# Spreading the gates of the second mixture of experts straight from SBUF rows

## The edit

The store of the second mixture's rows and the two broadcast reads are replaced by seven transfers. Each reads one row of `wT`, which is 1 KB on one partition of SBUF, 128 times, and writes it to the 128 partitions of `w_bc`. Each has a semaphore of its own, and each product waits for its own row. The first mixture keeps its way through memory.

```diff
-        w_bc_loaded = [sem(f"w_bc_loaded{n}") for n in range(len(W_BC_PARTS))]
+        w_bc_loaded = [sem(f"w_bc_loaded{n}") for n in range(E - 1)]
@@ the SyncE program
             sp.wait_ge(wT_read, 2)
-            sp.dma_start(w_rows[1][:, :], wT[0:E, :]).then_inc(w_stored, 16)
-            sp.wait_ge(w_stored, 32)
-            for n, (e0, e1) in enumerate(W_BC_PARTS):
-                rows = w_rows[1][e0:e1, :].unsqueeze(0).to_broadcast([P, e1 - e0, TOK])
-                sp.dma_start(w_bc[:, e0:e1, :], rows).then_inc(w_bc_loaded[n], 16)
+            for q in range(1, E):
+                sp.dma_start(w_bc[:, q - 1, :], wT[q - 1:q, :].unsqueeze(1).to_broadcast([1, P, TOK])).then_inc(w_bc_loaded[q - 1], 16)
@@ VectorE, combine(q)
-                for n, (e0, _) in enumerate(W_BC_PARTS):
-                    if e0 == q - 1:
-                        dve.wait_ge(w_bc_loaded[n], 16)
+                dve.wait_ge(w_bc_loaded[q - 1], 16)
                 dve.scalar_tensor_tensor(weighted[q - 1][:, :], y_bank(q)[:, 0:TOK], bias2(q), w_bc[:, q - 1, :],
                                          ALU.add, ALU.mult).then_inc(y_read, 1)
```

## The program it belongs to

```python
def _L0_ffn_ref(x, Wr1, br1, Wr2, br2, Ws1, bs1, Ws2, bs2, We1, be1, We2, be2):   # E = 8, K = 2, I = 512
    xf = x.reshape(-1, Cc)
    gates = jax.nn.softmax(jax.nn.relu(xf @ Wr1 + br1) @ Wr2 + br2, axis=-1)
    tg, ti = jax.lax.top_k(gates, K)
    tg = jax.nn.softmax(tg / K, axis=-1)
    out = jax.nn.silu(xf @ Ws1 + bs1) @ Ws2 + bs2
    for e in range(E):
        h = jax.nn.silu(xf @ We1[e] + be1[e]) @ We2[e] + be2[e]
        w = jnp.sum(tg * (ti == e), axis=-1)
        out = out + w[:, None] * h

x = x + 0.5 * _L0_ffn_ref(_layernorm(x), ...)     # first mixture
x = x + _L0_attn_ref(_layernorm(x), ...)          # state space
x = x + 0.5 * _L0_ffn_ref(_layernorm(x), ...)     # second mixture: the change is here
x = x + 0.5 * _L1_ffn_ref(_layernorm(x), ...)     # channel mixing
x = x + _L1_attn_ref(_layernorm(x), ...)          # splats
x = x + 0.5 * _L1_ffn_ref(_layernorm(x), ...)     # channel mixing
```

## Baseline

| what | value |
|---|---|
| median of 3 runs (lowest to highest) | 105.84 us (105.51 to 107.81) |
| the profiled execution's own time | 104.88 us |
| its span (slowest core; all cores) | 102.8 us (101.4 to 102.8) |
| PE busy, share of span | 94.3 us, 92% |
| DVE busy | 74.5 us, 72% |
| ACT busy | 70.3 us, 68% |
| POOL busy | 14.5 us, 14% |
| chain that ended last: PE, DVE, DMA | 56%, 19%, 11% |
| mean granted TensorE clock, all cores | 0.996 to 1.000 |

### One profiled run, no edit

One profiled execution on the slowest core, in us unless ns is written; L12 is line 12 of the kernel. 1 busy time (PEld: TensorE's weight loads), 2 busy tenths in 40 slices (PEclk: granted clock), 3 DMA queues, 4 the chain that ended last, 5 costly groups with the idle time before them and its releaser, 6 DMA issues.

```text
span 102.8 us, 2092 instructions; the slowest of 8 cores (101.4 to 102.8 us)
## 1 busy us (share of the span) xinstructions
PE 94.3 (92%) x716; PEld 87.7 (85%) x716; DVE 74.5 (72%) x256; ACT 70.3 (68%) x150; POOL 14.5 (14%) x28
## 2 busy tenths in 40 slices
PE   5989976999999999999979999999999999998890
PEld 5878865999999999789858999999999979886680
DVE  4654957559967999937683799986999594854852
ACT  4463539999577993779663749967777546968650
POOL 1000000002900000029910000000455400000000
PEclk9999999999999999999999999999999999999999
DMA  2999999970300000000000000007200000000001
GB/s 68 168 315 314 258 253 344 410 293 30 148 8 0 6 0 0 0 0 6 0 0 0 0 3 0 6 3 249 108 0 0 6 3 0 0 0 0 6 0 51
DMA packets 2634, 7.87 MB, mean 77 GB/s; under 512 B 304, under 2 KB 832, under 8 KB 2496
## 3 DMA queue, kind: packets, MB, share of 16 engines
q1 hardware_dynamic: 2624, 7.73, 24.3%
HBM read 7.59 MB, written 0.15 MB: 75 GB/s over the span
## 4 chain that ended last, share of the span: by engine, by line
PE 56%; DVE 19%; DMA 11%; issue 5%; ACT 4%; SPq 2%; DVEq 0%
DMA w_raw<-w 11%; PE z L936 7%; PE z L943 6%; PE z L946 6%; PE y L1011 3%; PE y L936 3%; PE y L946 3%; PE y L943 3%; DVE xh L534 2%; DVE w_lo L659 2%; DVE stat L522 2%; PE SF L1011 2%; PE y L1024 2%; DVE mv L526 2%; DVE x_res L671 1%
## 5 line engine op out<-in xcount | busy, mean ns | idle before, releaser
L409 ACT ACTIVATE h<-z,early_params 128x256 f32<-128x256 f32 x72 | 30.0, 474 | 7.4 <-PE z L946 6.9
L936 PE MATMUL z<-xT_hi,w_hi 128*128 128x256 f32 x72 | 21.4, 297 | 2.2 <-ACT h L409 1.1
L946 PE MATMUL z<-xT_hi,w_lo 128*128 128x256 f32 x70 | 19.7, 282 | 0.0
L943 PE MATMUL z<-xT_lo,w_hi 128*128 128x256 f32 x70 | 19.7, 281 | 0.0
L647 DVE TENSOR_TENSOR h_lo<-h,h_hi 128x512 fp32r<-128x512 f32 x20 | 14.6, 731 | 3.5 <-ACT h_hi L418 1.7
L936 PEld LDWEIGHTS z<-xT_hi,w_hi 128*128 128x128 f32 x72 | 13.6, 189 | 3.0 <-ACT h L409 1.3
L946 PEld LDWEIGHTS z<-xT_hi,w_lo 128*128 128x128 f32 x70 | 13.2, 188 | 0.2 <-DVE w_lo L659 0.2
L943 PEld LDWEIGHTS z<-xT_lo,w_hi 128*128 128x128 f32 x70 | 13.2, 189 | 0.0
L659 DVE TENSOR_TENSOR w_lo<-w_raw,w_hi 128x512 fp32r<-128x512 f32 x16 | 10.8, 684 | 2.9 <-ACT w_hi L423 2.9
L423 ACT ACTIVATE w_hi<-w_raw 128x512 fp32r<-128x512 f32 x15 | 9.7, 648 | 3.0 <-DMA w_raw<-w 3.0
L328 POOL TENSOR_TENSOR acc<-acc,weighted 128x256 f32<-128x256 f32 x6 | 5.2, 862 | 24.0 <-DVE weighted L709 23.5
(11 more groups left out here) (253 smaller groups left out, 203.1 us busy)
## 6 DMA issues: line engine op xcount, KB each, us to landing
w_raw<-w SPq DMA_DIRECT2D x8, 512.0 KB, 12.6
side_params<-side SPq DMA_DIRECT2D x1, 1221.0 KB, 17.1
w_bc<-w_rows SPq DMA_DIRECT2D x2, 384.0 KB, 4.9
w_raw<-w SPq DMA_DIRECT2D x2, 256.0 KB, 5.4
w_bc<-w_rows SPq DMA_DIRECT2D x1, 512.0 KB, 4.4
early_params<-early SPq DMA_DIRECT2D x1, 171.0 KB, 3.3
x_res<-x SPq DMA_DIRECT2D x1, 128.0 KB, 2.5
out<-x_res SPq DMA_DIRECT2D x2, 64.0 KB, 1.6
```

Source lines behind the costliest of these rows:

```text
L409: last = act.activation(h[n % H_BUFS][:, n2 * TOK:(n2 + 1) * TOK], z[n % Z_BANKS][:, n2 * TOK:(n2 + 1) * TOK], ACT.Silu, bias=bias1(q, i + ...
L936: pe.matmul(dst, hi, m_hi, start=start, stop=False)
L943: pe.matmul(dst, hi, m_lo, start=False, stop=False)
L946: return pe.matmul(dst, lo, m_hi, start=False, stop=stop)
```

## Measured

Run time went up by 19.7%.

The change makes the kernel slower: 126.22 us (median of 6 runs, 125.34 to 129.34) against 105.68 us before on the same chips (median of 6, 104.66 to 107.81), a ratio of 1.197 with a 95% interval of 1.187 to 1.207 (the ratio is of those runs alone in which neither half of the chip ran slow). The profiled execution took 125.34 us; its span is 123.3 us on the slowest core and 122.0 to 123.3 us over all eight.

The account below looks back on a forecast made before the run. The prediction took TensorE, not the gates, to bound the second mixture before the change. Late rows added about 23 us to 105.8, giving 129 us; the forecast was 128 us, range 105 to 138.

Parts of the forecast that it names:

- the detour through memory cost nothing: Second mixture: removing the 1.4 us store wins nothing, since the first product starts behind a split without VectorE idle time.
- The rate of a source partition: Second mixture's row reads: if one partition gives a sixteenth of 410 GB/s, 26 GB/s, a 131 KB row takes 5.1 us.
- The seven, served in order, take 36 us: Second mixture: rows land one after another, near 73 to 104 us, moving the last product from 80.59 to about 104.
- the first landing: Second mixture's first row: issued at 66.7 us, some 1.5 us of start, landing near 73 us, just in time.
- How a late row reaches the end: Second mixture: about 23 us reach the end, as VectorE waits in order and TensorE waits for its splits and banks.

## Looking back

### Why the prediction was right in direction and a little too high

**The main cause.** Each row of gates is read 128 times from a single partition of SBUF, and neighbouring partitions together gave only 26 GB/s: a row of 131 KB took 5.0 us, the seven rows landed 34.4 us after the first was issued, and the product with the last moved from 80.6 to 101.0 us of the span. That 20.4 us is the whole of the measured 20.5 us (126.22 against 105.68 us). It is the source: with seven transfers of the same size read from memory, the kernel took 104.8 to 107.3 us (105.1 to 107.6 before, beside it), and with packets of the same size read in SBUF from all 128 partitions it took 104.9 us, where a transfer landed 2.1 us after its issue.

**That the detour through memory cost nothing** was right. The prediction said that the 1.4 us of the store had slack, since the first product with gates started behind a split and without idle time. With seven transfers from all partitions (of other numbers than the gates) issued right behind the copy of the rows, no store and no wait for gates, the kernel took 104.92 us in its one run, no different from the 105.11 to 107.58 us beside it. So the change could win nothing even with a fast source.

**The rate of a source partition**, estimated from a sixteenth of the best rate of the loads (410/16 = 26 GB/s, 5.1 us a row), came out as forecast: measured were 5.00 and 4.93 us between the second and third landings and those before them. In part that was luck. The 410 GB/s were those of loads that write into SBUF, no row from before showed a read of one partition, and the prediction took the sixteenth as an "if". The Trainium skill, page "SBUF — State Buffer", section "Door 1: The DMA port swizzle", puts partitions 0 to 3 on one port and 4 to 7 on another, with 27.6 GB/s measured for partitions 0 to 3. The runs agree, with 26 GB/s, and show it on the reading side. The grouping agrees too: with the seven rows issued so that neighbours came from partitions 0 to 3 and from 4 to 6 in turn, the rate was 53 GB/s and the kernel took 119.2 us; with the rows on every fourth partition it was 57 GB/s, instruction fetches included, and 113.3 us. Seven groups gave no more than about two; why was not tested.

**"The seven, served in order, take 36 us" was the step that failed**, and it mis-sized the term: 23 us of delay where 20.4 were measured. The sum was 129 us and the forecast 128, where 126.2 were measured. Transfers from different groups of partitions are not served strictly one by one. Where row 4 (partition 3) meets row 5 (partition 4), from 87 to 89 us, the queue moved 53 GB/s, so two groups were read at once, and row 4 landed 3.83 us behind row 3, not 5.0. The last row came 3.00 us behind the one before. From 97 to 101 us the queue moved 21 GB/s, at most 84 KB of that row's 131 KB, so the rest had been read already. The other seven cores have the same pattern (4.2 to 4.3 us and 2.3 to 3.2 us); why the last row has this head start was not tried. Against this saving of some 3 us, the first landing was late: 7.7 us after the issue (66.54 to 74.24), where the prediction had 6.6, and so it was not just in time but made VectorE wait 1.61 us.

**How a late row reaches the end** was right: VectorE stood still for 21.3 us in seven waits, TensorE waited 11.5 us for splits queued behind them, and behind the last product the stage ended within 3 us. Not foreseen was the clock. In the idle gaps TensorE's granted clock fell to 0.50, that is 1.2 GHz. After the change this cost almost nothing: from the last product to the end of the span it took 22.2 us before (102.8 less 80.6) and 22.4 after (123.3 less 101.0), as the slower matmuls ran while the next row was awaited anyway. With the rows in alternating order it did cost. Behind the last landing a part of three experts' work was still to be done at half clock: the fourth product to the last took 5.0 us (88.28 to 93.30) against 4.2 before (76.35 to 80.59), and the next addition to x that waits for TensorE came 2.6 us behind the last product against 1.4.

### What to carry to other kernels

Before taking a detour through memory away, ask whether anything waits for it: here its 1.4 us lay in front of a product that would not have started earlier without it. A broadcast by DMA reads its source once for each destination, so count source bytes by the partitions that they come from: 0.9 MB out of seven neighbouring partitions took 34 us, while rows of the same size read from memory took 4.3 to 4.7 us each from issue to landing and overlapped. If a row must come straight from SBUF, put consecutive sources four partitions apart, as in the kernel that took 113.3 us (partitions 0, 4 and so on to 24; other distances were not run), and still expect about 55 GB/s.

### What the runs showed of the hardware

- The limit of 26 GB/s belongs to a group of neighbouring source partitions, not to a transfer: transfers alternating between partitions 0 to 3 and 4 to 6 ran at 53 GB/s together, against 26 in order. With the rows on every fourth partition they ran at 57, which fits about two transfers read at once.
- A slow transfer holds up the issue of the next. Seven issues took SyncE 3.15 us from memory, 4.92 us with a spread source, 22.7 us from neighbouring partitions in order, 15.6 us with the groups alternating and 14.6 us from every fourth partition. Here SyncE had nothing else to issue; what it does to a queue shared with loads was not run.
- TensorE's granted clock fell to 0.50 (1.2 GHz) in the second mixture after one gap of 5.45 us with the change and one of 4.35 us with the rows in alternating order; on the slowest core of the kernel with gates on every fourth partition, whose longest gap there was 2.33 us, it stayed at 1.00. The length of a gap alone does not decide it: on core 1 of that same execution the clock fell to 0.50 at 78.4 us, behind a gap of only 1.82 us, and it fell on five of the eight cores.
